# Chunk-sized lots turned on VectorE, six banks for the first factors, a split first x1, and spread weight loads

### What does this kernel compute?

```python
def layers(x0, k0, k1, k2):
    x, outputs = x0, []
    for k in (k0, k1, k2):                      # k0: 128x40x40, k1 and k2: 128x128x40
        x = jnp.einsum('bhd,bmd,ohm->bod', x, x0, k)
        outputs.append(jnp.sum(x, axis=-1))
    return jnp.concatenate(outputs, axis=1)     # 512 x 384

h = jnp.concatenate([layers(e, k0, k1, k2), dense_ctx], axis=1)   # 512 x 400
h = jnp.maximum(h @ W_top1 + b_top1, 0.0)       # 400 -> 512
h = jnp.maximum(h @ W_top2 + b_top2, 0.0)       # 512 -> 256
return h @ W_top3                               # 256 -> 1
```

### What was edited?

Every lot is now one chunk's (16 lots of 10 gathers), all with one code path, and the identifiers of the later lots are loaded once. VectorE turns a lot's parts straight into x0s by its own 32x32 transpose; TensorE's transposes, ScalarE's copies of them, the identity and two short runs of filler matmuls are gone. The shifted copies of the first chunk go to six PSUM banks. The first 128 columns of the first x1 are rounded and subtracted ahead of the other 384, and the first ten blocks wait for those alone. The last two fifths of k1 are issued once the first lot has landed, k2 is loaded in fifths behind the first three shifts, and the tower's weights in the second tile.

```diff
-AT_TURN_1, AT_U1_0 = 1, 3
-AT_PAIRS_0 = [8, 12, 15, 19, 23, 26, 30]
+AT_U1_0 = 4
+AT_PAIRS_0 = [9, 13, 16, 19, 23, 26, 30]
...
-AT_TURN = 34
 AT_SPLIT = 25
-HALF_SLOTS = TSLOTS // 2
-GATHER_FROM = AT_SPLIT + 5
-GATHER_AT = [GATHER_FROM + j * 37 // 10 for j in range(HK)]
-FIRST_AHEAD = 6
-EARLY_AT = [1, 3, 5, 7] + [9 + j * 31 // 10 for j in range(QK + HK)]
+AHEAD = 3
+GATHER_AT = [1, 3, 5, 8, 11, 14, 17]
+GATHER_FROM, GATHER_STEP = 20, 4
...
-    if t == 0 and q < 2:
-        return "F", 2 + q
-    if q % 2 or (t == TILES - 1 and q == 2):
-        return None
-    return "L", HT * t + q // 2 - 1
+    c = t * CHUNKS + q + 2
+    return c if c < LOTS else None
+
+
+def gather_at(k):
+
+    if k in GATHER_AT:
+        return AHEAD + GATHER_AT.index(k)
+    j = AHEAD + len(GATHER_AT) + (k - GATHER_FROM) // GATHER_STEP
+    if k >= GATHER_FROM and (k - GATHER_FROM) % GATHER_STEP == 0 and j < (LOTS - 2) * QK:
+        return j
+    return None
...
-    if lot_at(t, q):
-        items += [(AT_TURN, "T", lot_at(t, q))]
-    if t == q == 0:
-        items += [(AT_TURN_1, "T", ("F", 1))]
...
-        V_BANKS = (5, 6)
+        V_BANKS = (5, 6, 0, 1, 2, 3)
...
-            for i in range(5):
+
+            def load_fifth(out, name, i, s):
                 m = slice(i * M // 5, (i + 1) * M // 5)
-                sp.dma_start(k1raw[:, m, :], t_["k1"][:, m, :]).then_inc(s_k1[i], 16)
+                sp.dma_start(out[:, m, :], t_[name][:, m, :]).then_inc(s, 16)
+
+            for i in range(3):
+                load_fifth(k1raw, "k1", i, s_k1[i])
+            load(ids_later[:, :, :], "ids_later", s_ids[1])
+            sp.wait_ge(s_emb[0], QK * 16)
+            for i in range(3, 5):
+                load_fifth(k1raw, "k1", i, s_k1[i])
+
...
+                    if t == 0 and q < 3:
+                        for i in range(2 * q, min(2 * q + 2, 5)):
+                            load_fifth(k2w, "k2", i, s_k2)
+                    if t == 1 and q == 0:
+                        load_top()
 
             sp.wait_ge(s_zero, 5)
             spread(0, BASE + 2)
-            load(k2w[:, :, :], "k2", s_tail)
...
+                    j = gather_at(t * TSLOTS + k)
+                    if j is not None:
+                        gather(2 * QK + j)
+
+            find_rows(0)
+            pool.wait_ge(s_rows, 1)
+            for j in range(2 * QK + AHEAD):
+                gather(j)
+            find_rows(1)
             all_tiles(tile)
...
-            for i in range(4):
+            for i in range(3):
                 round_k1(i)
...
-            def took_turned(j):
-
-                nc.scalar.copy(x0_bd[:, j % HT * HROWS:(j % HT + 1) * HROWS, :],
-                               ps[:, U1_BANK, :].bitcast(BF16).rearrange("p (d b) -> p b d", d=D)
-                               ).then_inc(s_took, 1)
+                act.wait_ge(s_emb[c % 2], (c // 2 + 1) * (QK * 16))
+                if c >= 2:
+                    act.wait_ge(s_x0s, c - 1)
+                nc.scalar.copy(parts[:, c % 2, :, 0:QK], emb[:, c % 2, :, :].rearrange("p k d -> p d k")
+                               ).then_inc(s_part0, 1)
+
+            def split1(c):
+                act.wait_ge(s_rest, c + 1)
+                nc.scalar.copy(parts[:, c % 2, :, QK:2 * QK], rest[:, c % 2, :, :]).then_inc(s_part1, 1)
...
-            split0_first(0)
-            split1_first(0)
-            act.wait_ge(s_turned, 1)
-            took_turned_first(0, 0, s_x0s)
+            split0(0)
+            split1(0)
             took_u1(0, MISC, BASE + 1)
             took_pick(0, BASE, BASE + 2)
-            round_k1(4)
-            lead_x1(0, 0)
-            split0_first(1)
-            split1_first(1)
+            for i in range(3, 5):
+                round_k1(i)
+            act.wait_ge(s_mm1, K1B + BASE)
+            nc.scalar.copy(x1h[:, 0, 0:P], ps[:, ACC1, 0:P]).then_inc(s_x1h_first, 1)
+            act.wait_ge(s_x1l_first, 1)
+            nc.scalar.copy(x1h[:, 0, P:], ps[:, ACC1, P:]).then_inc(s_x1h, 1)
+            split0(1)
+            split1(1)
...
+            x0_bd = x0s[:, :].rearrange("p (b d) -> p d b", d=D)
+
+            def split_rest(c):
+                dve.wait_ge(s_part0, c + 1)
+                nc.vector.tensor_tensor(rest[:, c % 2, :, :], emb[:, c % 2, :, :].rearrange("p k d -> p d k"),
+                                        parts[:, c % 2, :, 0:QK], ALU.subtract).then_inc(s_rest, 1)
+
+            def split2(c):
+                dve.wait_ge(s_part1, c + 1)
+                nc.vector.tensor_tensor(parts[:, c % 2, :, 2 * QK:3 * QK], rest[:, c % 2, :, :],
+                                        parts[:, c % 2, :, QK:2 * QK], ALU.subtract).then_inc(s_parts, 1)
+
+            def turn(c):
+
+                q = c % CHUNKS
+                dve.wait_ge(s_parts, c + 1)
+                if c > CHUNKS:
+                    dve.wait_ge(s_misc, misc_count((c - 5) // CHUNKS, (c - 5) % CHUNKS, "PICK", 0))
+                nc.vector.transpose(x0_bd[:, :, q * QB:(q + 1) * QB], parts[:, c % 2, :, :]).then_inc(s_x0s, 1)
...
-            split_rest_first(0)
-            split2_first(0)
-            rest_k1(3)
+                            split2(lot_at(t, q))
+                        if s == AT_SPLIT + 8:
+                            turn(lot_at(t, q))
+
+            split_rest(0)
+            split2(0)
+            turn(0)
             for i in range(K1B):
                 dve.wait_ge(s_v_first, i + 1)
                 if i >= P1_RING:
                     dve.wait_ge(s_mm1, BASE + i + 1 - P1_RING)
                 if i == 0:
                     dve.wait_ge(s_took, BASE + 1)
-                multiply(i, u1[:, :], ps[0:KP, V_BANKS[i % 2], :])
-            rest_k1(4)
-            rest_x1(0, 0)
-            split_rest_first(1)
-            split2_first(1)
+                multiply(i, u1[:, :], ps[0:KP, V_BANKS[i % len(V_BANKS)], :])
+                if i in (2, 4):
+                    rest_k1(3 + i // 4)
+            dve.wait_ge(s_x1h_first, 1)
+            nc.vector.tensor_tensor(x1l[:, 0, 0:P], ps[:, ACC1, 0:P], x1h[:, 0, 0:P].bitcast(F32),
+                                    ALU.subtract).then_inc(s_x1l_first, 1)
+            dve.wait_ge(s_x1h, BASE + 1)
+            nc.vector.tensor_tensor(x1l[:, 0, P:], ps[:, ACC1, P:], x1h[:, 0, P:].bitcast(F32),
+                                    ALU.subtract).then_inc(s_x1l, 1)
+            split_rest(1)
+            split2(1)
+            turn(1)
...
-            def turn_first(c, bank, s):
-
-                out = ps[:, bank, :].bitcast(BF16)
-                for d in range(D):
-                    for f in range(QUICK):
-                        rows = slice(f * ROWS, (f + 1) * ROWS)
-                        last = nc.tensor.transpose(out[rows, d * QB:(d + 1) * QB], parts_first[rows, c % 2, d, :],
-                                                   ident_b[rows, rows])
-                last.then_inc(s, 1)
-
-            def turn():
-
-                out = ps[:, U1_BANK, :].bitcast(BF16)
-                for d in range(D):
-                    for f in range(HT):
-                        rows = slice(f * HROWS, (f + 1) * HROWS)
-                        last = nc.tensor.transpose(out[rows, d * HROWS:(d + 1) * HROWS],
-                                                   parts[rows, d, :, :].rearrange("p f k -> p (f k)"),
-                                                   ident_b[rows, rows])
-                last.then_inc(s_misc, 1)
-
-            def three_copies(q, bank, value):
+            def three_copies(c, bank, value):
+                q = c % CHUNKS
+                pe.wait_ge(s_x0s, c + 1)
...
-                if i >= 2:
-                    pe.wait_ge(s_p1, BASE + i - 1)
-                nc.tensor.matmul(ps[0:KP, V_BANKS[i % 2], :], copies[:, (i + 1) * KP:(i + 2) * KP], x0s[:, 0:CH],
+                if i >= len(V_BANKS):
+                    pe.wait_ge(s_p1, BASE + i - len(V_BANKS) + 1)
+                nc.tensor.matmul(ps[0:KP, V_BANKS[i % len(V_BANKS)], :], copies[:, (i + 1) * KP:(i + 2) * KP], x0s[:, 0:CH],
...
-                    if s == 0:
+                    if k == 0 and t == 0:
+                        pe.wait_ge(s_x1l_first, 1)
+                    elif s == 0 or (t == 0 and k == BLOCKS):
                         pe.wait_ge(s_x1l, c + (BASE + 1))
...
-            pe.wait_ge(s_first_parts, 1)
-            turn_first(0, 0, s_turned)
-            warm(KEEP_WARM[0])
-            pe.wait_ge(s_x0s, 1)
             three_copies(0, MISC, BASE + 1)
             shifted(0)
             turn_back(0, BASE + 2)
-            warm(KEEP_WARM[1])
-            shifted(1)
+            for i in range(1, len(V_BANKS)):
+                shifted(i)
             pe.wait_ge(s_k0w, 1)
             for i in range(K1B):
                 layer1(0, 0, i)
-                if i + 2 < K1B:
-                    shifted(i + 2)
+                if i + len(V_BANKS) < K1B:
+                    shifted(i + len(V_BANKS))
...
```

(154 more changed lines are left out.)

### Where does the old version spend its time?

One profiled execution on the slowest core, in us unless ns is written; L12 is line 12 of the kernel. 1 busy time (PEld: TensorE's weight loads), 2 busy tenths in 40 slices (PEclk: granted clock), 3 DMA queues, 4 the chain that ended last, 5 costly groups with the idle time before them and its releaser, 6 DMA issues.

```text
span 684.9 us, 11694 instructions
## 1 busy us (share of the span) xinstructions
PE 664.5 (97%) x3222; PEld 489.4 (71%) x3222; DVE 548.8 (80%) x1522; ACT 455.7 (67%) x1447; POOL 487.8 (71%) x427
## 2 busy tenths in 40 slices
PE   2889999999999999999999999999999999999998
PEld 1467777777887777777787777777787777777783
DVE  5578899989669898989669898989749898989910
ACT  3266867687466867777556876777557776768812
POOL 6779898878567788868657788878748564656710
PEclk9999999999999999999999999999999999999999
DMA  7362120203012030303103030302103020210000
GB/s 245 106 211 59 44 71 27 85 6 104 7 40 71 21 90 10 101 6 94 18 22 88 3 106 7 98 14 75 37 2 106 5 91 16 75 32 1 1 1 0
DMA packets 35399, 37.64 MB, mean 55 GB/s; under 512 B 17885, under 2 KB 21085, under 8 KB 35206
## 3 DMA queue, kind: packets, MB, share of 16 engines
q1 hardware_dynamic: 30214, 35.58, 16.3%
q0 software_dynamic: 5120, 1.32, 2.1%
HBM read 9.75 MB, written 0.00 MB: 14 GB/s over the span
## 4 chain that ended last, share of the span: by engine, by line
PE 94%; POOL 3%; DMA 1%; issue 1%; ACT 0%; DVE 0%; ACTq 0%; POOLq 0%
PE ps L832 66%; PE ps L798 13%; PE ps L813 5%; PE ps L807 5%; POOL emb_first L377 3%; PE ps L906 1%; DMA emb_first<-in_tables,rows_first 1%; PE ps L940 1%; PE ps L767 1%; PE ps L774 1%; PE ps L757 0%; PE ps L945 0%; DMA ids_first<-in_ids_first 0%; PE ps L782 0%; PE ps L911 0%
## 5 line engine op out<-in xcount | busy, mean ns | idle before, releaser
L412 POOL TENSOR_TENSOR acc<-acc,tmp_z 128x512 f32<-128x512 f32 x256 | 331.4, 1295 | 133.6 <-ACT tmp_z L530 124.1
L706 DVE SCALAR_TENSOR_TENSOR acc<-ps,x0t,acc 128x128 f32<-128x128 f32 x1152 | 322.8, 343 | 66.8 <-PE ps L832 64.7
L530 ACT ACTIVATE tmp_z<-ps,x0t 128x128 f32<-128x128 f32 x1024 | 293.5, 371 | 120.7 <-PE ps L832 119.6
L832 PE MATMUL ps<-k1h,x1h 128*128 128x512 f32 x640 | 306.4, 479 | 1.7 <-DVE x1l L661 1.7
L832 PE MATMUL ps<-k1l,x1h 128*128 128x512 f32 x640 | 253.6, 396 | 0.0
L832 PE MATMUL ps<-k1h,x1l 128*128 128x512 f32 x640 | 252.7, 395 | 0.0
L832 PEld LDWEIGHTS ps<-k1h,x1h 128*128 128x128 f32 x640 | 120.5, 188 | 54.5 <-DVE acc L706 22.4
L832 PEld LDWEIGHTS ps<-k1l,x1h 128*128 128x128 f32 x640 | 120.9, 189 | 40.9 <-issue 16.6
L832 PEld LDWEIGHTS ps<-k1h,x1l 128*128 128x128 f32 x640 | 120.7, 189 | 29.4
L383 POOL DMA_INDIRECT emb<-in_tables,rows_now x120 | 115.1, 959 | 20.1 <-POOL acc L412 8.3
L798 PE MATMUL ps<-p,k0w 120*128 120x512 f32 x224 | 114.5, 592 | 0.0
(11 more groups left out here) (62 smaller groups left out, 189.1 us busy)
## 6 DMA issues: line engine op xcount, KB each, us to landing
v<-u SPq DMA_DIRECT2D x315, 80.0 KB
k1raw<-in_k SPq DMA_DIRECT2D x5, 512.0 KB, 9.4
k2w<-in_k SPq DMA_DIRECT2D x1, 2560.0 KB
diag<-x0t SPq DMA_DIRECT2D x128, 10.0 KB
emb<-in_tables,rows_now POOLq DMA_INDIRECT x120
w<-in_W_top SPq DMA_DIRECT2D x1, 768.0 KB
emb_first<-in_tables,rows_first POOLq DMA_INDIRECT x40, 2.5
consts<-in_consts SPq DMA_DIRECT2D x1, 564.0 KB, 4.1
```

The costliest lines, as they stand in the source:

```text
L412: nc.gpsimd.tensor_tensor(acc[:, n % 2, ACC:, :], acc[:, n % 2, ACC:, :], tmp_z[:, (adds(k) - 1) % TMP_RING, :, :], ALU.add).then_inc(s_ad ...
L530: last_ = nc.scalar.activation(out[:, r, :], ps[:, k % BLK_BANKS, r * H:(r + 1) * H], ACT.Copy, scale=x0t[:, q % 2, n, m:m + 1])
L706: nc.vector.scalar_tensor_tensor(out=out, in0=src, scalar=factor, in1=out, op0=ALU.mult, op1=ALU.add).then_inc(s_y4, 1)
L832: mm = nc.tensor.matmul(ps[:, k % BLK_BANKS, :], x_[:, q % 2, cols], w_[:, R * b:R * (b + 1), :].rearrange("p m o -> p (m o)"), start=(i = ...
```

### How long did it take before?

| | before |
|---|---|
| time, median of 3 | 686.64 us (683.99 to 688.19) |
| the profiled execution | 686.99 us, span 684.9 us |
| TensorE matmul busy | 664.5 us (97%), mean granted clock 0.998 |
| VectorE busy | 548.8 us (80%) |
| ScalarE busy | 455.7 us (67%) |
| GpSimd busy | 487.8 us (71%) |
| DMA, bytes moved | 37.64 MB |
| the chain that ended last | TensorE 94%, GpSimd 3%, DMA 1%, issue 1% |

### Faster or slower?

The kernel now needs 1.6% more time.

The changed kernel takes 697.13 us (median of 4, 695.96 to 697.68), the kernel before 685.78 us on the same occasions (683.99 to 688.19). The ratio is 1.0161, with a 95% interval of 1.0124 to 1.0197: slower by 11 us, where 9 us less was forecast. The profiled spans are 694.2 and 684.9 us.

A forecast was written before the change was run, and what follows sets the result against it. TensorE's nearly gapless stream was taken as the bound, so work removed from it or an earlier start counts whole. Start 4.6 us plus stream 4.9 us made 9.5 us less, rounded down for friction: 677.5 us, range 672.5 to 683.5.

The forecast's parts named there:

- the price of the turn on VectorE: VectorE's turn of every chunk: estimated at 0.7 us from the 0.705 us of a large split.
- The 0.2 us allowed for smaller splits: VectorE's work in each chunk: 0.2 us more because the splits become smaller, on top of the turn's 0.7 us.
- 0.9 us a chunk: VectorE's added work, turn plus smaller splits: said to fit, as VectorE was busy 38.19 of 42 us.
- The rival: Twelve ordinary chunks: strided turn of 4 to 5 us makes VectorE the limit, about 690 us; chance of slower 0.06.
- The start: Up to the fifth block: 4.1 us earlier, less 0.4 for three copies, plus 0.9 from the clock, 4.6 us.
- The 0.9 us counted back for the clock: Over 34 to 76 us: the low granted clock costs 1.7 us, of which half, 0.9, is regained.
- The stream: TensorE's stream: six large turns at 0.62 us and two small at 0.6 leave it, 4.9 us saved.

### Why was the prediction wrong?

**The cause.** VectorE's turn writes x0s with one bf16 every 32 bytes and takes 2.37 us; the prediction had put it at 0.7 us. With that output made dense and nothing else altered the turn took 0.70 us and the kernel 675.61 us instead of 697.13. The 21.5 us between them are the measured price of the strided output in this kernel, more than the whole loss of 11 us against the kernel before. About 2 us of them may hang on the granted clock: three executions with the dense turn had a mean clock of 1.000 and took 675.5 to 675.7 us, the fourth had 0.997 and took 677.61.

**The step that failed: the price of the turn on VectorE.** No row of the kernel before held this operation, and the estimate took over the 0.705 us of a neighbour, a subtraction over 320 elements. A dense output took just that, which is luck, as the neighbour is another operation on fewer elements; for the output that the diff writes the price was 1.7 us short. The 0.2 us allowed for smaller splits was short as well: the two VectorE steps of a split take 0.71 and 0.63 us in the stream for every chunk, where the larger ones took 0.71 and 0.48 us for two chunks, so a chunk pays about 0.75 us more. The diff shows the pattern: the view of x0s puts d innermost and the turn writes b after b, 16 elements of 2 bytes apart. The Trainium skill, SBUF — State Buffer, section Door 1: The DMA port swizzle, in its note on 16-byte lines, says that each access on a new line pays a penalty and two or more on a line run at full rate. The first half agrees with the 2.37 and 2.49 us at 32 and 16 bytes; the second does not, as two elements to a line (8 bytes) took 1.33 us against 0.70 dense, and the measurement decides. The note also lists a stride of 8 bf16 as free; that is the 16-byte step, which took 2.49 us.

**The step that let it through: average slack taken for room at the place.** The prediction argued that VectorE was busy 38.19 us of 42 and that 0.9 us a chunk therefore fits. In the changed kernel it was busy 39.56 us of 42, still below the whole, and yet TensorE lost 1.24 us in this stretch. VectorE's spare time lies in the first 30.8 us of a chunk, where it now and then waits for TensorE; in the last 5.85 us it was busy 5.49 even before, without a turn. The turn was put there, directly behind a 1.52 us reduction, so for 3.5 us VectorE freed no PSUM bank. TensorE's blocks use four banks, every second one emptied by VectorE, and it stood for 1.23 us. All of the growth of a chunk, 1.74 us, lies in this last part. Cutting the turn into four pieces in other slots brought the kernel to 688.10 us and the chunk from 38.4 to 37.5 us, against 36.64 for a chunk without any turn: the crowding was about half of the loss. In the rest x1l, the remainder of the next chunk's x1, came late by 0.57 us in each of eleven chunks; that the length of the turn alone does this, wherever in the chunk it stands, is not shown.

**The rival was named, at too high a price.** The prediction's way to a slower kernel was a strided turn that makes VectorE the limit, but it wanted 4 to 5 us of turn for 1 us a chunk and ended near 690. A turn of 2.37 us was enough for 0.9 us over chunks that had had a turn on TensorE and 1.7 us over those that had not. The chance given to a slower kernel, 0.06, was far too low for a term that no row held.

**The start: 4.6 us forecast, 2.05 measured, mostly the same cause.** The 2.05 us are the lead in the second chunk, one of the two small turns that left TensorE included. The first block came at 32.88 us and not at 31.4: the first lot's turn took 2.31 us, TensorE, whose filler matmuls were gone too, stood idle 3.9 us before the first copies, and the granted clock behind that was 0.58 over 22 to 26 us. The second lot's turn, 2.35 us, held the first eviction until 36.81 us, so the fifth block started at 38.09 us and not at 36. One other part of this step held: the second lot's split ran straight behind x1 without a wait for its gather. The 0.9 us counted back for the clock did not come: it was 1.00 over 34 to 76 us (0.96 before), but 0.95 over the first 34 us (1.00 before), so the low stretch had only moved ahead of the first block. With the dense turn the idle time was 2.0 us and the clock stayed at 1.00 over both; the two blocks started at 30.68 and 34.40 us, and the second chunk's copies came at 69.30 us instead of 76.44. That is 7.1 us from the start, more than the 4.6 forecast.

**The stream: 4.9 us forecast.** Six large turns and two small ones were to give 0.62 and 0.6 us each. With the dense turn the thirteen chunks from the second to the fourteenth, which had held seven of the eight, shrank from 508.71 to 504.65 us, 4.1 us. This is what was left of two terms: each of the seven turns had lengthened its chunk by about 0.8 us (37.41 to 37.46 against 36.64), some 5.7 us together, and even the dense turn on VectorE lengthened each of ten ordinary chunks by about 0.17 us (36.8). So taking the transposes off TensorE was worth more than the prediction said, and the strided turn outweighed it. With the stream's turns given back to TensorE, one in each of fourteen chunks now, the kernel took 690.05 us: no wait for VectorE in the stream, but 0.77 us of TensorE for each turn.

What stays open is whether x0s can be kept in the order that a dense turn writes, with the reordering done by those who read it; the dense runs left the reordering out, and a kernel with it was not tried.

### What carries over to other kernels?

Before an operation is priced by a neighbour, compare the access patterns: the step between written elements decided between 0.70 and 2.37 us for the same 512 elements of a partition. When work moves onto an engine that frees another's buffers, do not ask whether its mean busy time has room, but how busy it is at that slot, and how long the longest stretch without a release becomes there, against the time that the buffers bridge. An operation that no row holds belongs in the range at its bad price, not only in the sentence on the rival.

### What did the runs show of the hardware?

VectorE's 32x32 turn of 128x512 bf16 took 0.70 us with its output dense, 1.33 us at a step of 8 bytes, 2.49 us at 16 and 2.37 us at 32: from 16 to 32 bytes the price no longer rose. A turn of a quarter, 128x128 at 32 bytes, took 0.78 us on average, and the sixty-four quarters kept VectorE busy for 43.1 us where the sixteen whole turns took 37.9. The Trainium skill, VectorE: DVE Perf Modes, section The three transpose paths, gives 0.311 us for a 128x128 bf16 turn on VectorE. Four times that, an estimate of 1.24 us, is above the 0.70 us measured dense and half of what the strided output took.

A turn on TensorE that the chain of waits booked at 0.62 us lengthened its chunk by 0.82 us in the kernel before (37.46 against 36.64 us): here a short burst of transposes cost the stream more than its share of the chain. With the turns of the stream on TensorE in the changed kernel it was 0.77 us each (37.41 against 36.64).
